# Running state of a linear attention accumulated in PSUM by TensorE, with the denominator formed apart from the numerator

## The edit

The running state goes into the same PSUM accumulation as the chunk's own part, as a product of the identity with `state`; VectorE's masking then writes the next `state` directly, and GpSimd's addition and the tile `added` are gone. The TensorE wait for the state moves ahead of the wait for `q_t`. The denominator is formed from the ninth column of `own`, the epsilon and the ninth column of the PSUM part in one instruction; the numerator's addition covers only the eight value columns.

```diff
--- before.py
+++ after.py
@@ -300,7 +300,6 @@
         q_kv = sb("q_kv", [P, H, VW, HD])
         own = sb("own", [P, H, VW])
         state = sb("state", [P, 2, H * VW])
-        added = sb("added", [P, H * VW])
         den = sb("den", [P, H])
         inv_den = sb("inv_den", [P, H])
         attn = sb("attn", [P, 2, D])
@@ -322,7 +321,7 @@
             logits_ok shifted_ok expo_ok picked_ok rank_ok
             expert_ok rows_ok xt_tr xt_ok up_w_pad up1_ok up3_ok silu_ok hid_ok
             y_ok ysb_ok qkv_ok roped_ok v_ok qk_ok q_tr qt_ok kv_ok sums_mm
-            times_ok parts_mm past_ok added_ok state_ok attn_ok attn_tr attnt_ok proj_ok x_ok own_v own_x summed_ok out_st v_ones""".split()
+            times_ok parts_mm den_ok past_ok state_ok attn_ok attn_tr attnt_ok proj_ok x_ok own_v own_x summed_ok out_st v_ones""".split()
         S = {n: sem(n) for n in names}
         xs_in = [sem(f"xs_in{i}") for i in range(RING)]
         w_in = [sem(f"w_in{i}") for i in range(W_RING)]
@@ -467,13 +466,6 @@
                 g.tensor_tensor(kv[:, c % 2], k.unsqueeze(2).to_broadcast([P, H, VW, HD]),
                                 v1[:, c % 2].unsqueeze(3).to_broadcast([P, H, VW, HD]),
                                 ALU.mult).then_inc(S["kv_ok"], 1)
-
-            def update(b, c):
-
-                g.wait_ge(S["added_ok"], b * TB + c + 1)
-                wait_from(g, S["parts_mm"], b * TB + c)
-                g.tensor_tensor(state[:, (c + 1) % 2, :], state[:, c % 2, :], added[:, :],
-                                ALU.add).then_inc(S["state_ok"], 1)
 
             def stage(b, k):
                 if COMBINE <= k < NORMALISE:
@@ -488,8 +480,6 @@
                     c, half = divmod(k - HALVES, 2)
                     if c + 1 < TB:
                         (key_values if half else rope_sum)(b, c + 1)
-                    if half == 1:
-                        update(b, c)
                     if (c, half) == (TB - 2, 1):
                         root(b, FFN_2, 0)
 
@@ -658,9 +648,10 @@
                 wait_from(pe, S["ysb_ok"], used["y"])
                 wait_from(pe, S["past_ok"], n)
                 pe.matmul(PARTS[:, 0:H * VW], qk[:, c % 2, D:2 * D],
-                          v1[:, c % 2].rearrange("p h v -> p (h v)"), start=True, stop=True)
+                          v1[:, c % 2].rearrange("p h v -> p (h v)"), start=True, stop=False)
+                pe.wait_ge(S["state_ok"], n + b + 1)
+                pe.matmul(PARTS[:, 0:H * VW], ident, state[:, c % 2, :], start=False, stop=True)
                 pe.wait_ge(S["qt_ok"], n + 1)
-                pe.wait_ge(S["state_ok"], n + b + 1)
                 pe.matmul(PARTS[:, H * VW:], q_t[:, c % 2, :], state[:, c % 2, :],
                           start=True, stop=True).then_inc(S["parts_mm"], 1)
                 used["parts"] = n + 1
@@ -1059,8 +1050,8 @@
             def update(b, c):
 
                 dve.wait_ge(S["parts_mm"], b * TB + c + 1)
-                dve.wait_ge(S["state_ok"], b * TB + c + b + 1)
-                v.tensor_tensor(added[:, :], PARTS[:, 0:H * VW], c_["own_head"], ALU.mult).then_inc(S["added_ok"], 1)
+                v.tensor_tensor(state[:, (c + 1) % 2, :], PARTS[:, 0:H * VW], c_["own_head"],
+                                ALU.mult).then_inc(S["state_ok"], 1)
 
             def divide(b, c):
 
@@ -1079,13 +1070,15 @@
                     tile_stats(b, FFN_2, c - 1)
                 dve.wait_ge(S["own_v"], reduced)
                 o = own[:, :, :]
-                v.tensor_tensor(o, o, PARTS[:, H * VW:].rearrange("p (h v) -> p h v", v=VW),
-                                ALU.add).then_inc(S["past_ok"], 1)
+                past = PARTS[:, H * VW:].rearrange("p (h v) -> p h v", v=VW)
+                v.scalar_tensor_tensor(den[:, :], o[:, :, HD], DEN_EPS, past[:, :, HD], ALU.add,
+                                       ALU.add).then_inc(S["den_ok"], 1)
+                v.tensor_tensor(o[:, :, 0:HD], o[:, :, 0:HD], past[:, :, 0:HD], ALU.add).then_inc(S["past_ok"], 1)
                 if c >= 2:
                     tile_aggr(b, FFN_2, c - 2)
+                dve.wait_ge(S["den_ok"], n + 1)
+                link(v.reciprocal(inv_den[:, :], den[:, :]))
                 dve.wait_ge(S["past_ok"], n + 1)
-                link(v.tensor_scalar_add(den[:, :], o[:, :, HD], DEN_EPS))
-                link(v.reciprocal(inv_den[:, :], den[:, :]))
                 wait_from(dve, S["attn_tr"], n - 1)
                 v.tensor_tensor(attn[:, c % 2, :].rearrange("p (h v) -> p h v", v=HD), o[:, :, 0:HD],
                                 inv_den[:, :].unsqueeze(2).to_broadcast([P, H, HD]),
```

## What the kernel has to compute

```python
# reference, cut
Q = relu(rope(x @ wq)); K = relu(rope(x @ wk)); v = x @ wv      # each b, l, h, d
kv_cumsum = cumsum(einsum('blhd,blhm->blhdm', K, v), axis=1)
k_cumsum = cumsum(K, axis=1)
numerator = einsum('blhd,blhdm->blhm', Q, kv_cumsum)
denominator = einsum('blhd,blhd->blh', Q, k_cumsum)[..., None]
out = (numerator / (denominator + 1e-6)).reshape(b, l, dim) @ wo
```

## Where the time went without the edit

| | |
|---|---|
| Time, median of 3 runs | 403.74 us (400.63 to 404.3) |
| The profiled execution | 401.67 us, span 399.8 us |
| Busy: PE / DVE / ACT / POOL | 310.6 / 231.3 / 144.2 / 248.2 us |
| Attention stretch 137 to 183 us, busy PE / DVE / ACT / POOL | 41.54 / 43.00 / 13.07 / 36.48 of 46 us, granted TensorE clock 1.00 |
| Mean granted TensorE clock | 0.948 |

### Profiler output for the unedited kernel

The page is one execution under the profiler, slowest core; times in us unless marked ns, Lnnn a source line. Parts: engine busy times, 40 slices in busy tenths (PEclk is TensorE's granted clock), DMA queues, the critical chain, the costliest instruction groups (busy, mean ns, idle before and its releaser), DMA issues.

```text
span 399.8 us, 8178 instructions
## 1 busy us (share of the span) xinstructions
PE 310.6 (78%) x2249; PEld 278.7 (70%) x2249; DVE 231.3 (58%) x814; ACT 144.2 (36%) x427; POOL 248.2 (62%) x253
## 2 busy tenths in 40 slices
PE   0821999998956998987852779898877799899870
PEld 0821999998845877766841668777767699798870
DVE  3792386222272699997496629999856922432123
ACT  1250474444412232322570233222226644344330
POOL 1305577777784878785325558787855277777760
PEclk9999999999976899999995789999999999999896
DMA  8514688766671231223116713212234767977535
GB/s 227 107 65 149 199 245 264 232 204 196 199 253 57 65 92 57 85 66 97 52 66 214 226 52 101 87 57 75 75 106 125 222 179 216 283 220 214 155 110 164
DMA packets 44202, 58.53 MB, mean 146 GB/s; under 512 B 6776, under 2 KB 38016, under 8 KB 44160
## 3 DMA queue, kind: packets, MB, share of 16 engines
q1 hardware_dynamic: 37120, 41.75, 35.3%
q0 software_dynamic: 5888, 12.07, 10.0%
q10 hardware_dynamic: 1152, 4.19, 3.0%
HBM read 46.58 MB, written 11.40 MB: 145 GB/s over the span
## 4 chain that ended last, share of the span: by engine, by line
PE 41%; POOL 20%; DVE 15%; DMA 10%; issue 9%; ACT 4%; SPq 1%; ACTq 0%; POOLq 0%; DVEq 0%
PE bank L581 18%; PE bank L609 10%; POOL kv L467 8%; POOL y_scr L444 5%; POOL xs L436 5%; PE bank L641 5%; DMA xs<-rows_scr,row_from 5%; PE bank L528 2%; DMA y_scr<-y_sb,row_i 2%; PE bank L593 2%; DVE at_lane L984 2%; DMA back<-y_scr 2%; DVE hid L1010 1%; DVE xn L881 1%; PE bank L537 1%
## 5 line engine op out<-in xcount | busy, mean ns | idle before, releaser
L581 PE MATMUL bank<-xs_t,w_up 128*128 128x128 f32 x1104 | 150.5, 288 | 9.8 <-DVE hid L1010 5.7
L581 PEld LDWEIGHTS bank<-xs_t,w_up 128*128 128x128 f32 x1104 | 140.4, 202 | 17.5 <-DVE hid L1010 7.2
L436 POOL DMA_INDIRECT xs<-rows_scr,row_from x92 | 89.6, 974 | 51.2 <-issue 24.2
L444 POOL DMA_INDIRECT y_scr<-y_sb,row_i x92 | 91.6, 996 | 46.2 <-ACT y_sb L776 29.0
L1010 DVE TENSOR_TENSOR hid<-silu,bank 128x384 f32<-128x384 f32 x92 | 50.6, 550 | 94.8 <-PE bank L581 92.7
L609 PE MATMUL bank<-w_sb,hid 128*128 x552 | 80.7, 284 | 3.8 <-DVE hid L1010 1.7
L609 PEld LDWEIGHTS bank<-w_sb,hid 128*128 128x128 f32 x552 | 71.1, 196 | 6.2 <-issue 5.3
L764 ACT ACTIVATE silu<-bank 128x384 f32<-128x384 f32 x92 | 45.1, 490 | 59.1 <-PE bank L581 56.6
L641 PE MATMUL bank<-kv,consts_sb 128*128 128x288 f32 x128 | 38.7, 425 | 7.3 <-POOL kv L467 7.2
L772 ACT ACTIVATE xs_t<-bank 128x128 f32<-128x128 f32 x92 | 25.3, 275 | 51.7 <-PE bank L593 51.7
L593 PE MATMUL bank<-consts_sb,xs 128*128 128x128 f32 x92 | 26.9, 293 | 18.2 <-DMA xs<-rows_scr,row_from 18.2
(11 more groups left out here) (100 smaller groups left out, 300.4 us busy)
## 6 DMA issues: line engine op xcount, KB each, us to landing
w_up<-in_L_ffn_w_dram SPq DMA_DIRECT2D x184, 176.0 KB
rows_scr<-rows ACTq DMA_DIRECT2D x8, 512.0 KB, 2.6
back<-y_scr SPq DMA_DIRECT2D x16, 256.0 KB, 4.0
xs<-rows_scr,row_from POOLq DMA_INDIRECT x92, 3.2
y_scr<-y_sb,row_i POOLq DMA_INDIRECT x92
x_sb<-in_L_attn_x_dram SPq DMA_DIRECT2D x4, 256.0 KB, 3.9
w_sb<-in_L_ffn_w_dram SPq DMA_DIRECT2D x2, 512.0 KB, 6.7
out_dram<-x_sb SPq DMA_DIRECT2D x8, 128.0 KB
```

What stands on the lines that cost most here:

```text
L436: g.indirect_dma_start(xs[:, n % RING, :], None, rows_scr[b], bass.IndirectOffsetOnAxis(ap=row_from[:, b, j:j + 1], axis=0)).then_inc(xs_i ...
L444: g.indirect_dma_start(y_scr[b], bass.IndirectOffsetOnAxis(ap=row_i[:, b, j:j + 1], axis=0), y_sb[:, b, j, :], None).then_inc(y_out[b], 16)
L581: ins = pe.matmul(up_bank[:, c * P:(c + 1) * P], w_up[:, n % W_RING, w, c * P:(c + 1) * P], xs_t[:, n % XT_RING, :], start=True, stop=True)
```

## Measured

The kernel now needs 1.4% less time.

The changed kernel takes 398.19 us (median of 12 runs, 393.71 to 400.46) against 403.09 us before (12 runs, 400.63 to 404.94). The medians differ by 4.9 us. The ratio is 0.9857, 95% interval 0.9821 to 0.9894: 5.8 us less, 4.3 to 7.2 us by the interval.

What follows compares the result with a forecast made beforehand. The prediction took a loop from GpSimd `kv` through VectorE's held `den` to `roped` and back as binding; 3.9 us from about 13 chunks plus 0.3 us from the tails gave 403.7 - 4.2 = 399.5 us, range 396.0 to 403.6.

Steps and rivals of the forecast that it cites:

- GpSimd's addition is not on the loop: GpSimd in each attention chunk: dropping the 0.50 us `state` add only lengthens its 1.02 us idle time before `roped`.
- The chain's step from TensorE into the scatter is no dependence: Attention chunk: `y_scr` stores the tile of the turn before, so the profile chain's step from TensorE into it binds nothing.
- The reciprocal runs under `kv`, `attn` is still held: VectorE beside GpSimd's `kv`: the earlier `den` lets the reciprocal run during `kv`, while `attn`, with two SBUF inputs, stays held.
- The loop loses about 0.3 us: Loop through GpSimd and VectorE in each chunk: it loses the reciprocal and the gaps around it, about 0.3 us.
- TensorE's product costs 0.2 to 0.3 us: TensorE in each chunk: one more product, 0.2 to 0.3 us, against 0.51 us idle, so about 0.3 us can be gained.
- A first chunk or two at a lower clock gain nothing: Start of attention: a first chunk or two gain 0, leaving about 13 steady chunks that gain.
- The strongest way to slower: Attention chunks: VectorE gains nothing, TensorE's extra product binds, 16 x 0.25 = 4 us, about 407.7 us; slower by over 1%: 0.06.
- The other rival: VectorE under `kv`: the reciprocal is held as well, saving only hundredths of a microsecond per chunk, about 403 us; no separate chance.
- The sum: Whole kernel: 3.9 us from about 13 steady chunks and perhaps 0.3 us from the attention tails, 403.7 - 4.2 = 399.5 us.

## Afterwards

### Why the prediction was right

The prediction was 399.5 us, range 396.0 to 403.6, and faster by over 1% as the likelier case by a little; measured were 398.19 us and a ratio of 0.9857 (0.9821 to 0.9894).

**The main cause** of the gain is one instruction's form. Before, the denominator's epsilon was added by a tensor_scalar from SBUF to SBUF on 16 elements per partition. GpSimd's 2.19 us product `kv` was then running, and the instruction could not end until 0.04 us after it: 0.93 us for 16 elements. Everything to the next `kv` hung on that: reciprocal, `attn`, rope products, GpSimd's `roped`, two DMA issues. Changing only this instruction's form in the kernel before, to a reduction over two SBUF columns (the epsilon in a spare column of `own`), cut the chunk, from one `kv` start to the next, from 6.84 to 6.54 us and the kernel's time to 400.31 us, 0.9951 (0.9918 to 0.9984). Putting one tensor_scalar of that size back into the changed kernel took the chunk back to 6.86 us and the time to 403.72 us; the same step as a reduction left the chunk at 6.54 us, though that kernel's time, 402.26 us, a ratio of 0.9974 (0.9936 to 1.0012), is not clear of the kernel before. The form alone thus gives 0.30 us a chunk. Forming the denominator from PSUM ahead of the numerator's addition, the state still added by GpSimd, gives 0.49 us: then `attn` also comes before GpSimd's addition. TensorE's new product takes back 0.10 us of this.

The same instruction in the kernel before with no `kv` beside it took 0.17 us (timeline, GpSimd and VectorE):

```profile
177.61 2.19 POOL L467 TENSOR_TENSOR kv<-qk,v 128x1152 f32<-128x1152 f32 x1
...
180.18 1.04 POOL L422 TENSOR_TENSOR rstd<-var_eps,neg_half 128x4 f32<-128x4 f32 x1
...
180.27 0.17 DVE L1087 TENSOR_SCALAR den<-own 128x16 f32<-128x16 f32 x1
...
180.77 0.29 DVE L1090 TENSOR_TENSOR attn<-own,inv_den 128x128 f32<-128x128 f32 x1
```

Point by point:

- **GpSimd's addition is not on the loop.** Right for this change. With the denominator's part alone, and the addition still there, the kernel took 397.21 us, ratio 0.9859 (0.9798 to 0.992), with 6.35 us chunks. With the state's part alone (the state through PSUM, the denominator as before) it took 403.85 us, 1.0041 (1.0008 to 1.0073), with 6.86 us chunks. It was too simple as a rule: with the form of one instruction changed alone, `attn` came just after the addition began in every second chunk, and the addition held it for 0.24 us.
- **The chain's step from TensorE into the scatter is no dependence; the loop is `kv`, denominator, reciprocal, `attn`, rope, `roped`, DMA issues.** Right. Removing the held step from that loop shortened every steady chunk, while TensorE's work between `kv` and the output copy stayed as it was.
- **The reciprocal runs under `kv`, `attn` is still held.** Both seen after the change: deep inside `kv` the reciprocal took 0.25 us and `attn` 1.46 us. By the Trainium skill, page "SBUF — State Buffer", section "Who interferes with whom", a VectorE instruction with two SBUF inputs contends with a GpSimd instruction that reads SBUF, and tensor_scalar can enter a mode that contends as well, while tensor_reduce never does on this chip; under `kv` the trace agrees, with 1.46 us against 0.29 for `attn`, 0.93 us for `den` under `kv` against 0.17 with no `kv` beside it, and 0.19 us for the reduction under it. It does not hold for every GpSimd instruction: under `rstd`, a power of four elements per partition from SBUF whose row lasts 1.04 us, `den` kept its 0.17 us and `attn` its 0.29 (lines above). In the steady chunks other than that one, though, `attn` now starts between 0.13 us before the end of `kv` and 0.1 us after it, and keeps its 0.29 us.
- **The loop loses about 0.3 us.** The term was too small. With the denominator's part alone it lost 6.84 - 6.35 = 0.49 us. `attn` used to end 0.65 us after `kv` (159.96 against 159.31) and now ends 0.16 us after it: apart from the reciprocal's 0.25 us and the gaps, part of `attn`'s own 0.29 us now passes under `kv`.
- **TensorE's product costs 0.2 to 0.3 us, and what it leaves of TensorE's 0.51 us of idle time before the first pieces, about 0.3 us, is what a chunk can gain.** The size was right, 0.24 us. The limit was not: the chunk lost 0.39 us, and that idle time is still 0.30 us in every second chunk of the first attention and none in the others. Nor does the product hide fully once the chunk is shorter. Its mean effect is 6.45 - 6.35 = 0.10 us per chunk. This reads as a second loop that takes in two chunks: `kv`, TensorE's pieces, the expert's down products, more pieces, the state and query products, VectorE's state, `own`, `attn` and rope, `roped`, and the `kv` after next. It lasts 170.30 - 157.38 = 12.92 us, so 6.46 us a chunk, and half of 0.24 is 0.12 us. This reading also gives the alternation of 6.34 and 6.58 us, and its absence with the denominator's part alone: 12.92 - 0.24 = 12.68 is just under two turns of 6.35 us. A step of about 0.17 us more on VectorE's part of it gave 6.54 us, 0.09 us more, again half. With the form alone changed there is no product, and two chunks still take 6.33 + 6.79 = 13.12 us: `den` comes after the numerator's addition there and `attn` is held by GpSimd's. That would fit the same loop. It is argued from these lengths; no run tests this loop by itself.
- **A first chunk or two at a lower clock gain nothing.** The first took 7.85 us before and 7.86 us after, the second of the first attention 6.85 and 6.81 us, but the second of the second attention fell from 6.85 to 6.35 us. The clock is not why the first gains nothing: in the second attention the granted clock was 0.77 at 233 to 237 us and 0.80 at 237 to 241 us before and 1.00 in both stretches after, and the chunk stayed the same.
- **The strongest way to slower: nothing gained on VectorE, and 16 products of 0.25 us, 4 us.** The state's part alone is that case, and it cost far less: 403.85 us, a ratio of 1.0041, with 0.9 us found in the trace. The other rival, the reciprocal held as well, did not come: it ran under `kv`.
- **The sum.** 0.3 us in 13 chunks and 0.3 us at the ends were forecast, 4.2 us. The two attentions gave 4.31 us and their tails (from the eighth `kv` to the normalisation) 0.18 and 0.15 us: 4.6 us, near the 4.9 us between the medians and the lower end of the 4.3 to 7.2 us by the ratio. Three sizes were off and worked against each other: 0.2 us too little on the loop, 0.1 us of TensorE left out, and 13 chunks where 11 gained, 0.39 us each. So the loop and its held step were right, TensorE's limit was not, and that the sum came so close is in part luck.

What stays open is the rest of the kernel, which adds or takes a few microseconds in single executions. In the profiled execution of the changed kernel, part of the attention's gain is lost just behind the second attention. Windows of 2 us (busy time and count by engine, granted clock, DMA share, GB/s):

```profile
289.00:291.00 2.00, 0.93 (x6) 0.74 (x6) 1.97 (x8) 0.28 (x1) 0.23 (x1) 0.99 0.74 213
291.00:293.00 2.00, 1.86 (x9) 1.89 (x10) 0.04 (x1) 0.60 (x1) 1.70 (x2) 0.50 0.11 33
293.00:295.00 2.00, 1.75 (x10) 1.52 (x9) 0.00 (x0) 0.70 (x2) 0.03 (x1) 0.66 0.14 33
```

The granted clock fell to 0.50, the 1.2 GHz level, after a stretch in which TensorE was busy 0.93 of 2 us; in the profiled execution of the kernel before it stayed at 1.00 there, though TensorE had been busy 0.88 of 2 us. The way from the normalisation (290.02 against 292.99 us) to the expansion of lanes (313.53 against 314.94 us) was 1.6 us longer. Over all seven profiled executions, of the two kernels and the five experiments, the clock fell there in two, the changed kernel and the one with the denominator's part alone, and in these the way took 23.52 and 23.37 us by the timeline; in the other five it took 21.96 to 21.99 us. Whether the earlier end of attention makes this likelier was not tested.

### What to carry to other kernels

When a tiny VectorE instruction takes much longer in one place than another of its size, compare its end with the end of the GpSimd instruction beside it: if they agree, try another form of it (here a reduction, or an operand in PSUM, in place of a tensor_scalar from SBUF) before its size. Find the loop by asking what each engine really waits for in program order, since a chain printed by the profile can pass through a coincidence. After one loop is cut, the next may span two iterations; then an added step costs half of itself per iteration. Alternating periods, as here, can be its sign. When a kernel's time varies by more than the change is worth, compare the length of one iteration as well.

### What the runs showed of the hardware

- A GpSimd product from SBUF (128x1152, 2.19 us) held a 128x16 tensor_scalar until 0.04 to 0.06 us after its own end, and a 128x128 tensor_tensor with two SBUF inputs until 0.15 to 0.17 us after it; a reciprocal (0.22 to 0.25 us), a scalar_tensor_tensor with a PSUM input (0.16 to 0.18 us) and a small reduction (0.14 to 0.19 us) passed under it. GpSimd's power of four elements per partition (`rstd`, 1.04 us) held neither a tensor_scalar (0.17 us) nor a tensor_tensor with two SBUF inputs (0.29 us).
- Even the short GpSimd addition of 0.50 us did this: where `attn` came just after it had begun, in every second chunk of the kernel with the form alone changed, `attn` took 0.53 us instead of 0.29. That was not expected. Half of 0.24 us per chunk is enough to put that kernel at 6.54 us and not at 6.35 to 6.45. That `attn` would have cost less without the addition in that kernel is inferred from the ends of the two instructions, not run.
